# Attention: which engine adds up the exponentials of eight of the twelve steps

### What does this kernel compute?

```python
q, k = _rope(split_heads(x @ Wq.T)), _rope(split_heads(x @ Wk.T))
v = split_heads(x @ Wv.T)
scores = jnp.einsum('bhqd,bhkd->bhqk', q, k) / math.sqrt(dk)
scores = jnp.where(causal[None, None], scores, -jnp.inf)
attn = jax.nn.softmax(scores, axis=-1)          # exp(scores - row maximum) / sum over keys
ctx = jnp.einsum('bhqk,bhkd->bhqd', attn, v)
```

### What was edited?

GpSimd adds up steps 1 to 3 of the first chunk into `total`, on the columns that each has, and TensorE then sums `total` on columns 128 to 511 after step 3 (`FIRST_TOTAL`), and of step 0 only columns 0 to 127. In the second chunk GpSimd adds up steps 4 to 7 in place of 4 to 6; its first addition there waits until TensorE has read the first chunk's total. The list of sums also enters the estimate by which `plan` places the units of the maxima.

```diff
-    POOLED = range(LAST[0] + 1, LAST[0] + 4)
-    LATE = range(POOLED[-1] + 3, POOLED[-1] + 5)
-    SUMS = [[s - 1] if s and s - 1 not in POOLED and s - 1 not in LATE else [] for s in range(NS + 1)]
+    POOLED = range(LAST[0] + 1, LAST[0] + 5)
+    FIRST = range(1, LAST[0] + 1)
+    FIRST_TOTAL = "first total"
+    LATE = range(POOLED[-1] + 2, POOLED[-1] + 4)
+    SUMS = [[s - 1] if s and s - 1 not in POOLED and s - 1 not in LATE and s - 1 not in FIRST else [] for s in range(NS + 1)]
+    SUMS[LAST[0] + 1] = [FIRST_TOTAL]
     SUMS[NS] = [None] + SUMS[NS]
...
+    def sum_width(s):
+        return P if s == 0 else TILE - P if s == FIRST_TOTAL else width(s)
...
     def plan():
...
-                now += sum(width(of) for of in (SUMS[s] if ORDER[part] > HG else [s - 1] if s else [])) * 1.9 + 60
+                now += sum(map(sum_width, SUMS[s]) if ORDER[part] > HG else map(width, [s - 1] if s else [])) * 1.9 + 60
...
             def values(b, g, s):
...
-                if s in POOLED or s in LATE:
+                if s in POOLED or s in LATE or s in FIRST:
                     last.then_inc(pv_done, 1)
...
             def sums(b, g, s):
-                c = CH - 1 if s is None else STEPS[s][0]
+                c = 0 if s == FIRST_TOTAL else CH - 1 if s is None else STEPS[s][0]
                 gg = b * NG + g
-                off = TILE - width(s)
+                off, to = (P, TILE) if s == FIRST_TOTAL else (0, P) if s == 0 else (TILE - width(s), TILE)
...
+                if s == FIRST_TOTAL:
+                    pe.wait_ge(first_added, (gg + 1) * len(FIRST))
-                of = total if s is None else probs[s % BUFS]
+                of = total if s in (None, FIRST_TOTAL) else probs[s % BUFS]
                 for i in range(HG):
-                    last = nc.tensor.matmul(acc[i * DK:(i + 1) * DK, 1, off:], ones[:], of[:, i, off:],
-                                            start=begin, stop=s in LAST, tile_position=(0, i * DK))
-                if s is not None:
+                    last = nc.tensor.matmul(acc[i * DK:(i + 1) * DK, 1, off:to], ones[:], of[:, i, off:to],
+                                            start=begin or s == FIRST_TOTAL, stop=s in (0, FIRST_TOTAL, LAST[1]),
+                                            tile_position=(0, i * DK))
+                if s == FIRST_TOTAL:
+                    last.then_inc(first_summed, 1)
+                elif s is not None:
                     last.then_inc(pv_done, 1)
...
             def exps(b, g, s, first=False):
...
-                if old in POOLED and s >= BUFS:
+                if s >= BUFS and old <= FIRST[-1]:
+                    act.wait_ge(first_added, (b * NG + g) * len(FIRST) + max(1, old))
+                elif old in POOLED and s >= BUFS:
                     act.wait_ge(added, (b * NG + g) * NADD + max(1, old - POOLED[0]))
...
             def evacuate(b, g, c):
...
+                if c == 0:
+                    act.wait_ge(first_summed, gg + 1)
...
             def add(b, g, s):
...
                 if n == 1:
-                    pool.wait_ge(pv_done, gg * NS + CR_PV)
+                    pool.wait_ge(first_summed, gg + 1)
...
+            def add_first(b, g, s):
+                gg, off = b * NG + g, TILE - width(s)
+                if s == FIRST[0]:
+                    pool.wait_ge(pv_done, gg * NS + CR_PV)
+                else:
+                    pool.wait_ge(first_added, gg * len(FIRST) + s - 1)
+                pool.wait_ge(masked, gg * len(DIAG) + DIAG.index(s) + 1)
+                so_far = probs[0] if s == FIRST[0] else total
+                nc.gpsimd.tensor_tensor(total[:, :, off:], so_far[:, :, off:], probs[s][:, :, off:], ALU.add).then_inc(first_added, 1)
 
             def group(b, g, first, last):
                 for s in range(NS):
                     if s in DIAG:
                         mask(b, g, s)
+                    if s in FIRST:
+                        add_first(b, g, s)
```

More of the change, by code:

```diff
@@ L799, in attend @@
         mask_due = sem("mask_due")
-        added, late_added = sem("added"), sem("late_added")
+        added, late_added, first_added, first_summed = (sem(n) for n in ("added", "late_added", "first_added", "first_summed"))
         NADD = len(POOLED) - 1
```

### Where does the old version spend its time?

The page is one execution under the profiler, slowest core; times in us unless marked ns, Lnnn a source line. Parts: engine busy times, 40 slices in busy tenths (PEclk is TensorE's granted clock), DMA queues, the critical chain, the costliest instruction groups (busy, mean ns, idle before and its releaser), DMA issues. The chain is left out here.

```text
span 2073.4 us, 31691 instructions
## 1 busy us (share of the span) xinstructions
PE 1997.0 (96%) x10676; PEld 1464.3 (71%) x10676; DVE 1223.5 (59%) x1906; ACT 954.0 (46%) x1770; POOL 1055.1 (51%) x769
## 2 busy tenths in 40 slices
PE   5999998999999999999977999999999999999998
PEld 4888875555555555554865888888888888888886
DVE  6666665777776777773653455544555546445522
ACT  2222213555564655565554554345443554345522
POOL 4666553433543443445584546745476455654524
PEclk9999998999999999999999999999999999999999
DMA  7545549545446435312962212422123311422112
GB/s 286 193 172 193 172 164 247 119 103 131 96 95 133 103 83 116 100 52 71 327 232 101 67 51 77 132 67 67 62 87 99 96 51 56 137 77 71 41 46 107
DMA packets 168134, 242.79 MB, mean 117 GB/s; under 512 B 8720, under 2 KB 100144, under 8 KB 163888
## 3 DMA queue, kind: packets, MB, share of 16 engines
q1 hardware_dynamic: 161552, 231.37, 38.0%
q10 hardware_dynamic: 6432, 9.47, 1.3%
HBM read 164.77 MB, written 75.51 MB: 116 GB/s over the span
## 5 line engine op out<-in xcount | busy, mean ns | idle before, releaser
L1047 ACT ACTIVATE attend_probs<-attend_trans 128x512 f32<-128x512 f32 (+3 forms) x768 | 336.0, 492 | 260.6 <-PE attend_trans L890 257.8
L131 DVE TENSOR_REDUCE top_maxima<-attend_score 128x1 f32<-128x384 f32 (+3 forms) x330 | 196.8, 633 | 94.2 <-PE attend_score L122 94.1
L1089 POOL TENSOR_SCALAR_AFFINE_SELECT attend_probs<-attend_probs 128x512 f32<-128x512 f32 x128 | 81.5, 637 | 269.4 <-ACT attend_probs L1047 269.4
L131 DVE TENSOR_REDUCE top_first<-attend_score 128x1 f32<-128x512 f32 x240 | 155.3, 685 | 34.4 <-PE attend_score L116 33.9
L906 PE MATMUL attend_acc<-attend_probs,attend_vs 128*32 128x512 f32 (+3 forms) x1536 | 165.1, 502 | 1.1 <-POOL attend_probs L1089 0.7
L1499 POOL TENSOR_TENSOR feed_w1l<-mlp_sums,feed_w1h 128x768 fp32r<-128x768 f32 (+1 forms) x62 | 81.5, 1314 | 121.3 <-ACT feed_w1h L1493 121.3
L1499 POOL TENSOR_TENSOR feed_w0l<-mlp_sums,feed_w0h 128x768 fp32r<-128x768 f32 (+1 forms) x62 | 80.1, 1291 | 123.0 <-ACT feed_w0h L1493 123.0
L1594 PE MATMUL mlp_banks<-feed_rows_h,feed_w1h 128*128 128x512 f32 x448 | 138.2, 390 | 4.5 <-POOL feed_w1l L1499 2.8
L1594 PE MATMUL mlp_banks<-feed_rows_h,feed_w0h 128*128 128x512 f32 x448 | 138.8, 391 | 2.6 <-ACT mlp_hidden L1603 1.7
L1594 PE MATMUL mlp_banks<-feed_rows_h,feed_w0l 128*128 128x512 f32 x448 | 138.4, 390 | 0.0
L1594 PE MATMUL mlp_banks<-feed_rows_l,feed_w0h 128*128 128x512 f32 x448 | 138.4, 390 | 0.0
(11 more groups left out here) (227 smaller groups left out, 4954.5 us busy)
## 6 DMA issues: line engine op xcount, KB each, us to landing
feed_raw<-w_guT SPq DMA_DIRECT2D x62, 512.0 KB, 4.5
mlp_wd_raw<-w_downT SPq DMA_DIRECT2D x64, 256.0 KB, 2.8
project_xt<-x SPq DMA_DIRECT2D x8, 1024.0 KB, 6.4
q_hi<-project_r_hi SPq DMA_DIRECT2D x16, 512.0 KB, 2.8
q_lo<-project_r_lo SPq DMA_DIRECT2D x16, 512.0 KB, 3.7
k_hi<-project_r_hi SPq DMA_DIRECT2D x16, 512.0 KB, 2.8
k_lo<-project_r_lo SPq DMA_DIRECT2D x16, 512.0 KB, 3.7
v<-top_v_out SPq DMA_DIRECT2D x32, 256.0 KB, 3.8
```

Source lines behind the costliest of these rows:

```text
L131: self.nc.vector.reduce_max(to, scored, AX.X).then_inc(self.unit_read, 1)
L1047: nc.scalar.activation(probs[s % BUFS][:, i, off:], trans[:, (s * HG + i) % RING, off:], ACT.Exp, scale=SCALE).then_inc(exp_done, 1)
L1089: nc.gpsimd.affine_select(block_, block_, [[0, HG], [1, P]], ALU.is_ge, 0.0, base=0, channel_multiplier=-1).then_inc(masked, 1)
```

### How long did it take before?

| | us |
|---|---|
| time, median of 3 runs | 2075.59 (2074.71 to 2075.96) |
| time of the profiled execution, and its span | 2075.32, 2073.4 |
| TensorE busy in 400 to 900 us (all attention) | 495.9 of 500 |
| VectorE, ScalarE, GpSimd busy there | 369.5, 287.4, 213.7 |
| one head group in the stretch below | 39.3 |
| first scores of the next group begin there at | 816.70 |

### Did it help?

The kernel needs nearly the same time, 0.48% less.

| | before | changed |
|---|---|---|
| median us (lowest to highest) | 2075.78 (2074.71 to 2076.64), 4 executions | 2064.60 (2060.77 to 2067.92), 4 executions |
| ratio to before, 95% interval | | 0.9952, 0.9940 to 0.9963 |
| the same, in a second set taken later | 2074.85, 15 executions | 2071.64 (2065.71 to 2074.94), 11 executions; 0.9984, 0.9974 to 0.9994 |
| mean granted clock of the sets | 0.987 (second set) | 0.982 and 0.979 |
| profiled execution, span | 2075.32, 2073.4 | 2067.92, 2065.9 |

The kernel became faster, by 11 us in one set and by 3 us in the other, where 27 were forecast. The two intervals don't overlap, so two sets of one kernel differ by more than their intervals say, and a comparison holds best within a set.

What follows compares the result with a forecast made beforehand. The prediction took TensorE to bound the stage: 2.76 us saved a group, about 1.9 net of waits, so 15 x 1.9 - 2 = 27 us off, to 2048 us, range 2034 to 2068.

Steps and rivals of the forecast that it cites:

- The sums cost 1.06, 0.85, 0.64 and 0.42 us, so 2.76 us go in a group.: TensorE's sums over keys: first chunk 2.97 us to 1.27, second chunk loses step 7's 1.06; 2.76 us saved a group.
- GpSimd's three additions and the mask take 14.8 us, and the units of the maxima that move into the stretch cover them up to 0.6 us.: Second chunk, up to the product with step 8's values: two or three units move in, TensorE waits 0 to 0.6 us.
- The slow case: Units don't fill the second chunk's stretch, maxima land late: TensorE waits 1.8 and 2 us, about 2092 us; chance 0.10.
- The turning moves behind the product, and the store may cost 0.3 to 1 us.: Before the next group's first scores: 2.8 us left where there were 4.3, so the maxima's store costs 0.3 to 1 us.
- Net about 1.9 us a group.: Each head group in attention: saving on TensorE's sums less the expected waits, about 1.9 us gained.
- The last group gives 2 us back.: Last head group, without maxima to fill GpSimd's stretch: some 2 us of the gain lost.

### Why was the prediction right in direction and wrong in size?

**The main cause.** The forecast was 27 us; the kernel gained 11 us in one set of executions and 3 in another, because more than half of the work that the change took off TensorE came back as idle time and as a lower clock. In 11 of the 16 groups of the first profiled execution TensorE had 26.8 us less to do, stood idle for 17.5 us in place of 4.1, and lost 6.8 us in place of 3.4 to its lower clock; 10.0 us were left, where 1.9 a group, 21, were forecast. (The loss to the clock is an estimate: windows of 5 us, each with its missing part of the clock, added up. The work is the rest.) In a second profiled execution of the changed kernel, from the second set, 27.4 us less work, 13.6 more of idle time and 5.2 more of lost clock left 8.6.

The largest piece is the late turning of the row maxima. The shorter sums make the plan put the turning behind the product with step 8's values; TensorE then waits for the store of the maxima in all 15 changes of group, 12.1 us in those 11 groups, and behind some of these waits it works on at half its clock. With the turning put ahead of that product, and the least time from unit to unit in the plan at 750 for 780 ns, these waits were gone but for one of 0.4 us, the 11 groups took 422.1 us in place of 429.1, and the kernel took 2056.92 us in place of 2064.60 (ratios 0.9921 and 0.9952, from different sets). Within one set, and with VectorE helping in the last group besides, it took 2058.64 us where the changed kernel took 2071.64: 13.0 us, about half of the 24 that were missing there. Which share the turning, the pace and the last group each have in it was not separated.

Point by point:

- *The sums cost 1.06, 0.85, 0.64 and 0.42 us, so 2.76 us go in a group.* Roughly right, 0.2 to 0.3 us too much. TensorE's busy time in a group fell from 39.24 to 36.8 us, 2.4 us. The durations overlap with the next product; from the start of a sum to that of the next product the trace of the kernel before has 0.99, 0.78, 0.57 and 0.36, which gives 2.55 us.
- *GpSimd's three additions and the mask take 14.8 us, and the units of the maxima that move into the stretch cover them up to 0.6 us.* Right: 14.7 us, and TensorE waited 0.17 to 0.23 us in seven groups and less in the others but the last. The cover is narrow. With units and turning put back to the places of before, the turning waited 0.84 to 1.16 us for VectorE and the mask ended at the moment at which TensorE came for it. The slow case put this wait at 1.8 us; the forecast's own rows give 1.2 (14.8 us against 14.7 less 1.06). In all, GpSimd's busy time in a group rose by 13.9 us, not 11.6, as two later masks were drawn out to 2.2 and 1.5 us; TensorE did not wait for those.
- *The turning moves behind the product, and the store may cost 0.3 to 1 us.* Right in mechanism and at the upper end: 0.8 to 1.05 us as a rule, 2.46 and 2.65 us once each. Four units moved into the stretch, not two or three: by the plan, 17 in place of 21 of the 38 stand ahead of the first chunk's last sum.
- *Net about 1.9 us a group.* **This is the step that failed.** Undisturbed groups gained 1.25 to 1.6 us, and the 11 groups together 10.0 us, 0.9 each; in the second profiled execution 8.6, 0.8 each. By the estimate above, the 1.0 us missing in a group is about a third each of work (2.4 us saved and not 2.76), of waits (1.2 us and not the 0.9 that the forecast took off) and of clock (0.3 us, in the second execution 0.5), which the forecast put at nothing. The granted clock had stayed at 1.00 in every group before but the one at the turn of the loop. Now it falls behind some of the new waits, though not at once: after a wait of 1.04 us a first pair of products of 512 columns took 0.73 us as ever, and the next pair 1.22. In the group with the wait of 2.46 us a sum of 1.04 us took 1.93:

```profile
569.83 0.73 PE L898 MATMUL attend_trans<-third_q,third_k 98*128 98x512 f32 x2 [2.46 <-DMA third_q<-top_lo]
...
572.25 1.93 PE L932 MATMUL attend_acc<-top_v_out,attend_ones 128*32 128x512 f32 x8
```

The granted clock was 0.50 there, 1.2 in place of 2.4 GHz, and such a group lost about 1.6 us more than its wait.

- *The last group gives 2 us back.* Too small by the traces: 19.5 us from its first full addition to the output products became 27.2 in the first profiled execution and 23.4 in the second, 7.7 and 3.9 us more. In the first, TensorE waited 3.55 and 2.77 us for masks and worked on at half its clock:

```profile
951.38 1.93 PE L914 MATMUL attend_acc<-attend_probs,attend_vs 128*32 128x512 f32 x8 [3.55 <-POOL attend_probs L1106]
```

When VectorE took two of the three additions there, the stretch was 20.0 us again, yet the median stayed (2063.57 us, ratio 0.9952 as without it), and so it did together with the earlier turning (ratio 0.9923 against 0.9921, from different sets). A gain of some 4 us would not show in these sets, so what that group costs in the end is open.

That the clock and not only the waits took the gain shows in the executions of one and the same kernel: 11 of the changed one went from 2065.71 us at a mean clock of 0.981 to 2074.31 at 0.976. An estimate at equal clock, mean span times mean clock, is 2046 us before (second set) and 2025 after in both sets: 21 us gone, waits included, of which the clock (0.987 before, 0.982 and 0.979 after) gave 10 and 18 back. It is rough, as the mean clock counts idle stretches too; with the 1.5 us for 0.001 of clock that the 11 executions give, carried on to the clock of before, the gain of the second set at equal clock comes to 16 us. Not all of that hangs on the store's waits. The loss to the clock, added up by windows of 5 us as above over a whole profiled execution, was 24.0 us before and 39.1 and 37.5 after; of what was added, 3.4 and 5.2 us lie in the 11 groups, 6.8 and 3.4 in 900 to 985 us, where the last group is, and the rest elsewhere. With the turning earlier the 11 groups lost no more than before, but the whole execution still 34.8. The first chunk's part alone shows the same: with GpSimd adding up steps 1 to 3 and the second chunk left as before, undisturbed groups were 0.7 to 0.9 us shorter than before, and the kernel took 2077.50 us, ratio 1.0019, at a mean clock of 0.979.

The Trainium skill (TensorE: Matmul & The Clock Gate, section "HAM oscillation — how this bites in real kernels") describes a kernel that waits for DMA again and again and finds TensorE at its lower clock each time it goes on. This case agrees in kind: the added falls from 400 to 900 us follow waits for the store, and with those waits taken away they are gone. It differs in that only some of the waits do it: of 13 waits for the store there in the second profiled execution, three were followed by slow products.

What stays open: why an undisturbed group stops at 37.6 us with the store's waits gone, 0.9 us above 39.25 less 2.55 (0.29 of it is a wait for ScalarE, and TensorE is busy 0.45 us longer than with the store's wait); why only some of the waits are followed by a lower clock; and why the mean clock of the changed kernel was 0.982 in one set and 0.979 in another.

### What carries over to other kernels?

When TensorE is full, a small wait that comes back in every round can cost more than its length: here three of 13 waits of 0.8 to 1.9 us were followed by a lower clock, at some 1.6 us each. Look for the wait first and price it with the clock, compare executions by their mean clock, and compare kernels within one set. Where a plan places work by an estimate of time, a change of the estimate moves everything behind it; follow the last item of the plan, here the turning and its store, to whoever waits for it. If several engines come due within a microsecond, undoing one wait can bring out the next, as here the wait for VectorE when the units and the turning were put back; the gain was more in even groups than in shorter ones.

### What did the runs show of the hardware?

- A transfer of 16 KB took 2.1 us from issue to landing in one group of the kernel before and 3.1 to 3.6 us in one of the changed kernel, whose second issue itself lasted 1.85 us in place of 0.59; TensorE's wait there was 2.46 us. In the second profiled execution the issue at the same place lasted 1.45 us and the wait 1.91. The issue is not all of it: the store of the first change of group landed 3.9 us after an issue of 0.59, and the wait was 2.65. What slows them is not shown. SyncE's issues in the changed kernel, that group and another:

```profile
566.12 1.85 SPq L158 DMA_DIRECT2D third_q<-top_lo  x1
607.09 0.59 SPq L158 DMA_DIRECT2D attend_qs<-top_lo  x1
```

- A mask of 0.64 us on GpSimd took 2.16 us when it began 0.08 us after an addition of two tiles on VectorE (changed kernel, VectorE then GpSimd); it ended half a microsecond after that addition:

```profile
804.12 1.75 DVE L992 TENSOR_TENSOR top_v_out<-top_v_out,attend_probs 128x1536 f32<-128x1536 f32 x1
```

```profile
804.20 2.16 POOL L1106 TENSOR_SCALAR_AFFINE_SELECT attend_probs<-attend_probs 128x512 f32<-128x512 f32 x1 [1.71 <-ACT attend_probs L1062]
```

The Trainium skill (SBUF — State Buffer, section "Terms") says that VectorE and GpSimd arbitrate for one pair of ports and that the loser blocks for the whole instruction; these two rows agree.
